# Order of TensorE's work inside an attention step: the products between two pairs of tiles

**Profile.** The page is one execution under the profiler, slowest core; times in us unless marked ns, Lnnn a source line. Parts: engine busy times, 40 slices in busy tenths (PEclk is TensorE's granted clock), DMA queues, the critical chain, the costliest instruction groups (busy, mean ns, idle before and its releaser), DMA issues.

```text
span 1451.2 us, 15321 instructions
## 1 busy us (share of the span) xinstructions
PE 1157.4 (80%) x5000; PEld 553.7 (38%) x5000; DVE 628.0 (43%) x1092; ACT 559.1 (39%) x1161; POOL 606.7 (42%) x495
## 2 busy tenths in 40 slices
PE   5488888898886878895968997997859989772797
PEld 2344333333432333432344442443324545242343
DVE  0256544454433554433434542254434556332244
ACT  0005655574644534432323453543323444411111
POOL 3003444544533445532424864545234536455122
PEclk9688998999998989998989999999978999975899
DMA  8353333333423211232322323132236220104332
GB/s 340 125 168 118 95 97 96 98 104 87 121 95 120 77 42 54 66 102 90 98 75 86 108 69 107 36 86 72 82 92 186 80 73 24 59 0 175 112 114 67
DMA packets 85666, 141.48 MB, mean 97 GB/s; under 512 B 12146, under 2 KB 28146, under 8 KB 85578
## 3 DMA queue, kind: packets, MB, share of 16 engines
q1 hardware_dynamic: 81036, 125.65, 28.5%
q0 software_dynamic: 4544, 14.77, 2.6%
HBM read 89.43 MB, written 51.74 MB: 97 GB/s over the span
## 4 chain that ended last, share of the span: by engine, by line
PE 52%; DMA 22%; DVE 7%; SPq 6%; issue 5%; ACT 4%; POOL 4%; POOLq 0%; DVEq 0%; ACTq 0%
DMA qst<-m_row 11%; PE ps L946 8%; PE ps L1072 8%; PE ps L987 7%; PE ps L965 6%; PE ps L1040 5%; PE ps L1200 5%; PE ps L997 3%; SPq L327 3%; DMA k_sc<-area 2%; DMA rec_sc<-rcomp 2%; DVE m_part L1226 2%; PE ps L951 2%; DMA qst<-q_sc 2%; POOL area L695 2%
## 5 line engine op out<-in xcount | busy, mean ns | idle before, releaser
L695 POOL TENSOR_TENSOR area<-area 128x512 f32<-128x512 f32 x320 | 397.5, 1274 | 511.6 <-PE ps L987 504.5
L826 ACT ACTIVATE area<-ps 128x512 f32<-128x512 f32 x640 | 342.5, 600 | 324.6 <-PE ps L965 243.3
L1226 DVE TENSOR_REDUCE m_part<-ps 128x1 f32<-128x512 f32 x512 | 332.4, 685 | 223.5 <-PE ps L946 223.0
L946 PE MATMUL ps<-kst,qst 96*128 96x512 f32 x512 | 261.7, 515 | 134.6 <-DMA qst<-m_row 90.1
L946 PEld LDWEIGHTS ps<-kst,qst 96*128 96x128 f32 x512 | 105.5, 207 | 314.1 <-DVE m_part L1226 138.4
L965 PE MATMUL ps<-qst,kst 97*128 97x512 f32 x512 | 200.6, 437 | 20.2 <-ACT area L826 11.5
L987 PE MATMUL ps<-area,vall 128*32 128x512 f32 x1280 | 183.0, 646 | 0.0
L965 PEld LDWEIGHTS ps<-qst,kst 97*128 97x128 f32 x512 | 106.8, 210 | 50.9 <-ACT area L826 19.0
L1228 DVE TENSOR_REDUCE m_part<-ps 128x2 f32<-128x512 f32 x128 | 85.9, 681 | 77.7 <-PE ps L954 77.6
L951 PE MATMUL ps<-kst,qst 96*128 96x256 f32 x256 | 75.2, 377 | 38.9 <-DMA qst<-m_row 15.0
L689 POOL TENSOR_TENSOR atta<-atta,dn 128x512 f32<-128x512 f32 x17 | 21.7, 1274 | 179.4 <-DVE dn L1296 179.4
(11 more groups left out here) (153 smaller groups left out, 1090.9 us busy)
## 6 DMA issues: line engine op xcount, KB each, us to landing
q_sc<-area SPq DMA_DIRECT2D x96, 256.0 KB
qst<-q_sc SPq DMA_DIRECT2D x32, 768.0 KB, 5.9
area<-mask_dram SPq DMA_DIRECT2D x64, 256.0 KB, 3.0
area<-ew_dram SPq DMA_DIRECT2D x8, 1024.0 KB, 8.9
xs_sc<-pc POOLq DMA_DIRECT2D x8, 774.0 KB, 15.5
atta<-xs_sc SPq DMA_DIRECT2D x20, 258.0 KB, 2.7
xty<-xT_dram SPq DMA_DIRECT2D x4, 1024.0 KB, 15.3
xres<-x_dram SPq DMA_DIRECT2D x16, 256.0 KB, 3.9
```

Source lines behind the costliest of these rows:

```text
L695: nc.gpsimd.tensor_tensor(probs[slot(2 * q)][:, h, :], probs[slot(2 * q)][:, h, :], probs[1][:, h, :], ALU.add).then_inc(s["dadd"], 1)
L826: nc.scalar.activation(probs[slot(n)][:, h, :], ps[:, (4 * n + h) % 3, :], ACT.Exp, scale=SCALE).then_inc(s["exp"], 1)
L946: last = mm(ps[:, bank, :], qst[0:R, u % 3, h, i * P:(i + 1) * P], kst[0:R, k * S + half * 512:k * S + half * 512 + 512], start=True, stop ...
L1226: nc.vector.reduce_max(m_part[:, n // 2, n % 2:n % 2 + 1], ps[:, bank, :], AX.X).then_inc(s["a_red"], 1)
```

**Old kernel.**

- time, median of 3 runs: 1456.58 us (1452.56 to 1457.45)
- profiled execution: its own time / its span: 1453.32 us / 1451.2 us
- TensorE busy: 1157.4 us, 80%
- VectorE, ScalarE, GpSimd busy: 628.0, 559.1, 606.7 us
- granted TensorE clock, mean: 0.894
- chain that ended last: PE 52%, DMA 22%, DVE 7%, SPq 6%, issue 5%, ACT 4%, POOL 4%

**Computes.**

```python
attn = jnp.einsum('bghnd,bhsd->bghns', q, k) * scaling      # self-attention
attn = jax.nn.softmax(attn, axis=-1)
out = jnp.einsum('bghns,bhsd->bghnd', attn, v)
...
scores = jnp.einsum('bhqd,bhkd->bhqk', Q, K) / jnp.sqrt(jnp.float32(D))   # cross-attention
scores = jnp.where(mask == 1, jnp.float32(-1000000000.0), scores)
attn = jax.nn.softmax(scores, axis=-1)
...
x = _layernorm(x + _L0_attn_ref(x, ...), axis=-1)
x = _layernorm(x + _L0_xattn_ref(x, ctx_1024, ctx_1024, mask, ...), axis=-1)
x = _layernorm(x + _L0_ffn_ref(x, ...), axis=-1)
```

**Modification.** Before, a step ran its eight tiles, then the first jobs, the products of the step before, the sums and the second jobs. Now it runs two tiles of maxima and two of scores in turn, then the products of the step before, then the other two of each, and then the first jobs, the sums and the second jobs. What the other engines run, and in which order, stays as it was; so do all tiles and banks.

```diff
-                    for what, j in (("a", 0), ("s", 0), ("a", 1), ("s", 1), ("s", 2), ("a", 2), ("s", 3), ("a", 3)):
-                        if what == "s":
-                            score_tile(n, j)
-                        elif g is not None:
+                for half in range(2):
+                    for j in range(2 * half, 2 * half + 2) if n < NSTEP else ():
+                        if g is not None:
                             max_tile(g, j)
+                        score_tile(n, j)
+                    if half == 0 and 1 <= n <= NSTEP:
+                        products(n - 1)
                 for job in FILL[n, 0]:
                     job_at(job)
-                if 1 <= n <= NSTEP:
-                    products(n - 1)
                 if n % 2 and 3 <= n <= NSTEP + 1:
                     sums((n - 3) // 2)
                 for job in FILL[n, 1]:
```

**Forecast.** The prediction took TensorE to bound the quiet stretch of self-attention where the change acts, with no work removed. Its terms, 20 + 7 + 7 - 12 - 4 = +18 us, gave 1475 us, range 1446 to 1500.

**After the run.** Run time went up by 2.4%.

| | before | after |
|---|---|---|
| time, median | 1454.99 us (1452.56 to 1457.45) | 1490.22 us (1487.57 to 1495.95) |
| ratio | | 1.0244, 95% interval 1.0223 to 1.0265: slower |
| span of the profiled execution | 1451.2 us | 1485.5 us |
| TensorE idle (span less busy time) | 293.8 us | 311.1 us |
| granted TensorE clock, mean | 0.894 | 0.887 |

A forecast was written before the change was run, and what follows sets the result against it.

The forecast's parts named there:

- The sums lost their neighbour: Self- and cross-attention steps with sums: TensorE enters and leaves 32-column groups twice, about 0.2 + 0.1 us more in 80 steps; 20 us.
- VectorE's pace: Next step's first maximum waits for its bank, 0.2 us in about 35 steps, 7 us; closely followed maxima ease, -12 us.
- Job T behind the products: Row of maxima starts up to 1.0 us later; TensorE waited for it 14 times, queued transfers hide about half: 7 us.
- longer steps that vanish in them: Some 4 us of longer steps vanish in TensorE's waits for the row of maxima: -4 us.
- The strongest case for a faster kernel: Entering products costs nothing, spread maxima return 0.2 us in 128 steps, less 7 us for job T: about 1438 us; faster 0.22.

**Why the direction was right and the sum too small.**

The forecast was slower, 1475 us with a range of 1446 to 1500; 1490 came, 35 us over the kernel before instead of 18. No single cost makes the 35 us: the change slowed the kernel because it pulled apart work that had stood together or had covered a wait. By place, the trace has 12.8 us in the first two steps of the units of self-attention, 9.9 us in its other steps up to step 116, and 11.0 us from the last products of self-attention to the end.

By cause, the largest term that was sized is the one that the forecast put first: sums that stand alone cost about 16 us. Products between the tiles cost about 11 to 18, jobs without the products behind them about 9, the later row of maxima about 8, ScalarE's late copy about 7, and VectorE gives back about 7. Together that is over 40 us, more than came. The first two are estimates that carry a price per step, measured in quiet steps (steps without jobs), to all steps, and the terms overlap, so their sum proves nothing about the whole. That 1490 lies in the range owes something to luck and to its width: three of these costs, the products between the tiles, the jobs' cover and the late copy, stood in no term of the forecast.

**The sums lost their neighbour: right.** The forecast was 20 us, 0.25 us in each of 80 steps. With the sums of 34 steps put one tile behind their products, and all else as before, the kernel was 1.0043 times as slow (1.0023 to 1.0062), 6.2 / 34 = 0.18 us each, 80 x 0.2 = 16 us as an estimate. By the interval of that run it is 0.10 to 0.27 us each. TensorE ran products, one tile and sums in 1.00 + 0.43 + 1.00 us instead of 0.89 + 0.97 + 0.34 us. The page "TensorEngine Tiling (Array Packing)" of the Trainium skill, section Key Properties, says that changing the tiling mode drains TensorE; the 0.2 us agree with that.

**Products between the tiles: not in the sum as a term of its own.** With VectorE's reductions halved in both kernels, so that it held up no quiet step, the change still lost some 0.07 to 0.11 us in a quiet step without sums. Over 160 steps that is an estimate of 11 to 18 us.

**VectorE's pace: right in sign.** The forecast was 7 us of new waits and 12 us back, net -5. With halved reductions the gap was 1.0293 instead of 1.0244, so VectorE's pace lessens the loss by some 7 us, give or take 5 by the intervals. The new waits were where they were expected, ahead of a step's first maximum: the next weights came after 0.52 us of idle, and the matmul began 0.47 us after the tile before it where other tiles took 0.23. That is 0.24 us, near the 0.2 that the forecast had.

**Job T behind the products: near in size, but part of it in another place.** Job T makes the row of maxima that the next unit waits for. The forecast was 7 us for the 14 such waits of self-attention, less 4 us of longer steps that vanish in them. There T started only 0.24 us later in most units, because it had waited for VectorE before too (3.69 us after the step's first maximum, then 3.92). ScalarE copied the row and the transfer went out 0.6 us later, yet in ten of the 14 the next unit began at the same time within 0.2 us: 14.51 and 14.52 us after the first maximum of T's step in unit 1, 13.68 and 13.67 in unit 9. What held the row up there lay in the transfers, not in TensorE. Three units began 0.6 to 1.4 us later and one 0.7 us earlier; over all 14 pairs of steps it was 2.8 us. The waits for rows grew by 12.4 us, most of it no loss: the products that used to run behind T moved ahead of it.

In cross-attention, which the forecast left out, it was a loss. There the next unit begins right behind the step with T. A step with T and no other job, before:

```profile
961.31 0.27 PE L1043 MATMUL ps<-ident,m_fin 128*16 128x128 f32 x1
961.51 1.06 PE L987 MATMUL ps<-area,vall 128*32 128x512 f32 x8
962.40 1.04 PE L997 MATMUL ps<-area,ones 128*32 128x512 f32 x8
963.73 0.50 PE L951 MATMUL ps<-kst,qst 96*128 96x256 f32 x2 [0.29 <-DMA qst<-m_row]
```

and after, the same step:

```profile
988.53 0.27 PE L1043 MATMUL ps<-ident,m_fin 128*16 128x128 f32 x1
988.74 1.07 PE L997 MATMUL ps<-area,ones 128*32 128x512 f32 x8
991.32 0.50 PE L951 MATMUL ps<-kst,qst 96*128 96x256 f32 x2 [1.51 <-DMA qst<-m_row]
```

From T to the next unit it took 2.42 and 2.79 us, and T now began 5.05 us after the step's first maximum instead of 3.86. So this step took 7.84 us instead of 6.28, and 8.78 us in the kernel that put the sums, too, ahead of T. In the five steps of this kind whose wait had lasted 1.2 us or less, the wait grew by 5.2 us and the steps by 6.3 us; about 5 us are an estimate of what the later row cost there. In two others the wait had lasted near 9 us, and these steps kept their time within 0.5 us.

**The cover behind the jobs: the step that was missing.** All jobs of the steps share one PSUM bank, and the next job waits until ScalarE or VectorE has emptied it. The products stood behind each first job. In cross-attention, before (timeline, the jobs L1079 and L1082 around the products):

```profile
1200.99 0.66 PE L1079 MATMUL ps<-ident,xty 128*128 128x128 f32 x4 [0.27 <-DVE lg L1290]
1201.58 1.06 PE L987 MATMUL ps<-area,vall 128*32 128x512 f32 x8
1202.58 1.06 PE L1082 MATMUL ps<-rw_s,vall 128*128 128x8 f32 x8
```

and after, the same two jobs:

```profile
1232.02 0.66 PE L1079 MATMUL ps<-ident,xty 128*128 128x128 f32 x4 [0.26 <-DVE lg L1290]
1233.36 1.06 PE L1082 MATMUL ps<-rw_s,vall 128*128 128x8 f32 x8 [0.69 <-ACT vall L806]
```

Before, the products cover the copy; after, TensorE waits 0.69 us for it, and the products cost their 1 us elsewhere. From the first steps to the last, TensorE's waits at jobs rose by 9.3 us (16.4 to 25.7), 7.3 of them in cross-attention. With cross-attention alone in the old order the kernel came down to 1.0142 times the time before, and these waits fell again; but that run also brought T back ahead of the products. From the other side, with products and sums ahead of all jobs in the kernel before, it became 5.7% slower. That includes a later T as well, so the 9 us of the cover are read from the waits; no run shows them alone.

**ScalarE's late copy: the other step that was missing.** A unit begins with a wait for its row, and behind it TensorE runs slowly. Timeline after, where a unit's last products are followed by the copy and the next unit's first products:

```profile
475.05 1.94 PE L987 MATMUL ps<-area,vall 128*32 128x512 f32 x8
...
480.26 0.58 ACT L833 ACTIVATE atta<-ps 128x512 f32<-128x512 f32 x1
...
480.89 1.06 PE L987 MATMUL ps<-area,vall 128*32 128x512 f32 x8 [0.86 <-ACT atta L833]
```

ScalarE makes all four exponentials of the step before it copies. Two of those score tiles now come behind the products, so the copy comes 5.2 us after the products began. Before, the copy came 2.0 us after they began (461.75 to 463.75 us), and the next products had no wait. Moving the copy ahead of the third exponential, with nothing else changed, brought the change from 1.0244 to 1.0197 times the time before, some 7 us; the intervals overlap slightly, but the wait fell from 5.4 to 0.3 us and the first pairs of steps in the units lost 6.6 us instead of 12.8.

**The strongest case for a faster kernel** was 1438 us, by products that cost nothing to enter and maxima that are spread. The spread maxima gave back some 7 us by the halved reductions, not the 0.2 us in each of 128 steps that it needed, and each lone group of sums cost 0.18 us.

What stays open: the rest of the 12.8 us in the first steps of the units, 6.6 us, overlaps with the per-step prices above and was not taken apart; nor was the 11.0 us behind self-attention parted by a run into T, the cover and the prices per step. With the old order in the units' first steps alone the kernel took 1.0195 times the time before, 7 us less than the change; 9 us were saved in them and 6 us came back as a longer cross-attention, for a reason that stays open.

**What to carry to other kernels.**

Work that depends on nothing near it is a filler, and its place counts: before moving it, list what it covers now (a bank being emptied behind a job, a copy on another engine) and price those waits without it. Keep groups of the same narrow tiling side by side, since each lone group cost some 0.2 us here, unless one of them covers something where it stands: with the sums moved back beside the products the changed kernel lost another 20 us. A wait that grows is a loss only if the event at its end came later; compare that event's time from a common start, and do so at each place that waits, as the same later row cost nothing in most units of self-attention and over 1 us each in several of cross-attention.

**What the runs showed of the hardware.**

Behind the long waits for a row TensorE was granted half its clock. The windows of the kernel after, a unit's first tiles and a later stretch (span of the window, busy time of each engine, then PEclk, the share of time that the DMA engines were busy, and GB/s):

```profile
473.10:476.90 3.80, 3.80 (x12) 1.30 (x12) 1.39 (x2) 1.19 (x2) 0.00 (x0) 0.50 0.87 206
484.00:494.00 10.00, 9.93 (x56) 3.95 (x52) 5.82 (x10) 8.35 (x23) 7.17 (x7) 1.00 0.20 63
```

In this trace that was so behind all 14 waits for a row that lasted 4.9 us or more; behind the waits of 1.5 to 1.7 us in cross-attention the full clock was granted. At half the clock a tile took 0.43 instead of 0.23 us, and the products 1.86 instead of 1.00 us, so such a wait costs more than itself. The mean clock fell from 0.894 to 0.887 with the change, to 0.877 with the sums back at the products and to 0.876 in the kernel before with all jobs behind products and sums. It doesn't rank the kernels: with the old order in the units' first steps it was 0.880, and that kernel was 7 us faster than the change. The page "TensorE: Matmul & The Clock Gate" of the Trainium skill, Part 1, names the two levels, 1.2 and 2.4 GHz; the 0.50 and 1.00 of these windows agree.
